# A gated recurrence with two half-states: beta and v spread in other TensorE tile shapes, and a new order of TensorE's work

## The chip, the core and the metric

The kernel is one program on one core of a Trainium2 chip. The metric is the device time of one execution in microseconds (us). Everything the program does counts: a projection stage, the recurrence that is changed here, and the feed-forward and attention stages behind it.

## What is computed

The input is 32 sequences of 512 tokens and 256 features. The changed part is the first layer's recurrence, for 32 sequences and 8 heads, each with a 32x32 state S:

```python
def step(S, inp):
    k, v, q, beta = inp
    kn = k / (jnp.linalg.norm(k, axis=-1, keepdims=True) + 1e-06)
    retrieved = jnp.einsum('bhij,bhj->bhi', S, kn)
    delta = v - retrieved
    S = jnp.tanh(beta[..., None] * S + delta[..., None] * kn[..., None, :])
    Sq = jnp.einsum('bhij,bhj->bhi', S, q)
    out = Sq * jax.nn.silu(Sq)
    return (S, out)
```

It runs 512 times, and each step needs the state of the one before. The layers behind it (a feed-forward with routed tokens, a causal attention, the feed-forward again) are the same in both kernels.

## The kernel before

`scan_phase` holds the recurrence. The state is cut into two halves, u = 0 and 1, each a tile of 128 partitions by 1024 columns in f32, with two buffers (`par`). For each half and step:

- `front` (TensorE): two matmuls (L222) spread beta from a few rows of the tile `rows` to 128x1024 in the PSUM tile `acc`; one matmul (L225) spreads v into `ret`; four matmuls (L228), each giving 32 output partitions, subtract the retrieval from it.
- VectorE: L292 multiplies `acc` by the state (signal `scaled_ready`), L294 masks `ret` into `dm` (signal `delta_ready`).
- `back` (TensorE): four f32 matmuls (L246) add the outer products of `kr` and `dm` to `acc`. It waits for both signals of VectorE.
- ScalarE: `squash` (L307) writes tanh of `acc` as the new state.
- `readout` (TensorE, L236): four matmuls, each giving 32 output partitions, of the new state with q. ScalarE copies them out (`copy_out`, L311).

The order on TensorE is written out by hand in `steps`: readout(0), back(0), front(1), readout(1), front(0) of the next step, back(1). The loop body holds 16 steps; `pe.Fori` runs it 31 times and a last copy follows, in which the last step has no front(0) of a next step. VectorE goes half 0, half 1. ScalarE goes squash(0), copy_out(0), copy_out(1), squash(1).

A matmul's operands occupy partitions, and by their number and place a part of TensorE's array: beta comes in two sets of 12 rows at partitions 64 and 96, v in 48 rows at partition 0, the outer products use 64 rows at 0 and 64 at 64 with 128 output partitions, retrieval and readout use 128 rows and 32 output partitions.

GpSimd prepares `kz`, `qz` and `kr` of eight steps ahead of them (`expand`), SyncE loads chunks and rows and stores the results.

Of the kernel before, what the change touches and what calls it, by code (L numbers as in the profile page):

```python
# [13 lines left out]
ALU = mybir.AluOpType  # L14
# [35 lines left out]
def scan_phase(nc, kT, qT, kN, vR, bR, cell, T):  # L50
# [3 lines left out]
    TC, TS = 32, 8  # L54
    with ExitStack() as ctx:
# [24 lines left out]
        ret = ps("ret", [P, 2, 512])  # L80
        sq = ps("sq", [P, 2, 512])

        consts_made, masks_done = map(sem, ("s_cmade", "s_masks"))
        state_ready = [sem(f"s_state{u}") for u in (0, 1)]
        beta_ready = [sem(f"s_beta{u}") for u in (0, 1)]
        scaled_ready = [sem(f"s_scaled{u}") for u in (0, 1)]
# [14 lines left out]
        NS = T // TS  # L101
# [3 lines left out]
        @block.sync  # L105
        def _(sp):
            def load_chunk(c, r):
                now = bass.ds(c * TC, TC)
                sp.dma_start(kbuf[:, r], kT[:, :, now]).then_inc(loaded[r], 16)
                sp.dma_start(qbuf[:, r], qT[:, :, now]).then_inc(loaded[r], 16)  # L110
                for z in range(4):
                    sp.dma_start(krow[32 * z:32 * z + 32, r], kN[now].rearrange("t (u z) (r j) -> r t u z j", u=2, j=32)[:, :, :, z]
                                 ).then_inc(loaded[r], 16)

            def load_rows(m, e):
                now = bass.ds(m * TS, TS)
                sp.dma_start(rows[0:48, e, :, :, 0:256], vR[:, now].rearrange("r t u c -> r (t u) c")).then_inc(rows_loaded[e], 16)
                for w in (0, 1):
                    sp.dma_start(rows[64 + 32 * w:76 + 32 * w, e].rearrange("k t u c -> k (t u c)"),
                                 bR[w, :, now].rearrange("k t u c -> k (t u c)")).then_inc(rows_loaded[e], 16)  # L120

            def store(m, e):
                for c in range(8):
                    sp.dma_start(cell[bass.ds(m * TS, TS), :, c].rearrange("t u p i -> p t u i"),
                                 qo[c::8, e, :, :, 32 * c:32 * c + 32]).then_inc(stored[e], 16)

            def after(m, e, rows_ahead, chunk):

                sp.wait_ge(ret_ready[1], m * TS + TS)
                if rows_ahead:  # L130
                    load_rows(m + 2, e)
                if chunk is not None:
                    sp.wait_ge(expanded, m * EX + 2 * EX)
                    load_chunk(*chunk)
                for u in (0, 1):
                    sp.wait_ge(sq_copied[u], m * TS + TS + 1)
                store(m, e)

            load_chunk(0, 0)
            load_rows(0, 0)  # L140
            load_rows(1, 1)
            load_chunk(1, 1)
            with nc.allow_non_contiguous_dma(reason="one column"):
                sp.dma_start(qlast[:], qT[:, :, T:T + 1]).then_inc(last_loaded, 16)
            with sp.Fori(0, NS // 8 - 1) as n:
                for k in range(8):
                    after(n * 8 + k, k % 2, True, (n * 2 + 2 + k // 4, k // 4) if k % 4 == 2 else None)
            for m in range(NS - 8, NS):
                after(m, m % 2, m + 2 < NS, None)
            for u in (0, 1):  # L150
                sp.wait_ge(sq_copied[u], T + 2)
            for c in range(8):
                sp.dma_start(cell[T:T + 1, :, c].rearrange("t u p i -> p t u i"),
                             qo[c::8, 0, 0:1, :, 32 * c:32 * c + 32]).then_inc(stored[0], 16)
            sp.wait_ge(stored[0], STORES * (NS // 2 + 2))
            sp.wait_ge(stored[1], STORES * (NS // 2 + 1))

        @block.gpsimd
        def _(pool):
# [16 lines left out]
            select(col4[:], [[32, 4], [4, 8]], 3, -1, ALU.is_ge, 0.0)  # L176
            for s in range(3):
                pool.wait_ge(consts_made, 11 + 3 * s)
                select(spread_v[:].rearrange("p (z c q) -> p z c q", z=4, c=8), [[-12, 4], [0, 8], [-1, 4]], -4 * s, 1, ALU.not_equal, 1.0)
                for w in (0, 1):  # L180
                    if w:
                        pool.wait_ge(consts_made, 13 + 3 * s)
                    select(spread_b[:].rearrange("p (q j) -> p q j", q=4), [[-1, 4], [0, 32]], -64 - 32 * w - 4 * s, 1, ALU.not_equal, 1.0)
            pool.wait_ge(masks_done, 3)

            def expand(m, r, k, e):
# [26 lines left out]
        def _(pe):  # L213
            pe.sem_inc(outer_ready[1], AHEAD)
            pe.wait_ge(consts_made, CONSTS)

            def front(u, t, par, e, k):

                pe.wait_ge(state_ready[u], t + 1)
                for w in (0, 1):  # L220
                    b = 64 + 32 * w
                    mm = nc.tensor.matmul(acc[:, u, 512 * w:512 * w + 512], spread_b[b:b + 12], rows[b:b + 12, e, k, u],  # L222
                                          start=True, stop=False, skip_group_check=True)
                mm.then_inc(beta_ready[u], 1)
                nc.tensor.matmul(ret[:, u, 0:256], spread_v[0:48], rows[0:48, e, k, u, 0:256],  # L225
                                 start=True, stop=False, skip_group_check=True)
                for z in range(4):
                    mm = nc.tensor.matmul(ret[32 * z:32 * z + 32, u, 0:256], kz[:, e, k, 4 * u + z], state[:, par, u, 256 * z:256 * z + 256],  # L228
                                          start=False, stop=True, skip_group_check=True)
                mm.then_inc(ret_ready[u], 1)  # L230
# [6 lines left out]
                                          start=True, stop=True, skip_group_check=True)  # L237
                mm.then_inc(sq_ready[u], 1)

            def back(u, t, e, k):  # L240
                pe.wait_ge(scaled_ready[u], t + 1)
                pe.wait_ge(delta_ready[u], t + 1)
                for a in (0, 1):
                    for w in (0, 1):
                        z = 2 * w + a
                        mm = nc.tensor.matmul(acc[:, u, 256 * z:256 * z + 256], kr[64 * w:64 * w + 64, e, k, u, a],  # L246
                                              dm[64 * w:64 * w + 64, u], start=False, stop=True, skip_group_check=True)
                mm.then_inc(outer_ready[u], 1)
# [6 lines left out]
            def steps(n, last=False):  # L255
                for s in range(2 * TS):
                    t = n * 2 * TS + s
                    e, k, par = s // TS, s % TS, s % 2
                    readout(0, t, par, lambda g: qz[:, e, k, g])
                    back(0, t, e, k)  # L260
                    front(1, t, par, e, k)
                    readout(1, t, par, lambda g: qz[:, e, k, g])
                    if not (last and s == 2 * TS - 1):
                        s2 = (s + 1) % (2 * TS)
                        if s2 % TS == 0:
                            arrive((n * 2 + (s + 1) // TS), n + (s + 1) // (2 * TS), s2 // TS)
                        front(0, t + 1, s2 % 2, s2 // TS, s2 % TS)
                    back(1, t, e, k)

            arrive(0, 0, 0)  # L270
            front(0, 0, 0, 0, 0)
            with pe.Fori(0, NS // 2 - 1) as n:
                steps(n)
            steps(NS // 2 - 1, last=True)
# [6 lines left out]
        def _(dve):  # L281
            for u in (0, 1):
                nc.vector.memset(state[:, 0, u], 0.0).then_inc(state_ready[u], 1)
            dve.wait_ge(consts_made, CONSTS)
            nc.vector.tensor_reduce(rowaq[:].rearrange("p a q -> p (a q)"), row4[:].rearrange("p a q w c -> p (a q) (w c)"), AX_X, ALU.add).then_inc(masks_done, 1)
            nc.vector.tensor_reduce(colm[:], col4[:].rearrange("p z c -> p c z"), AX_X, ALU.add).then_inc(masks_done, 1)
# [14 lines left out]
        @block.scalar  # L301
        def _(act):
            credit(act, [(stored[0], STORES), (stored[1], STORES), (sq_copied[0], 1), (sq_copied[1], 1)])

            def squash(u, t, par):
                act.wait_ge(outer_ready[u], t + 1 + (AHEAD if u else 0))
                nc.scalar.activation(state[:, 1 - par, u], acc[:, u], ACT.Tanh).then_inc(state_ready[u], 1)  # L307

            def copy_out(u, t, e, k):
                act.wait_ge(sq_ready[u], t + 1)  # L310
                nc.scalar.copy(qo[:, e, k, u], sq[:, u, 0:256]).then_inc(sq_copied[u], 1)  # L311

            with act.Fori(0, NS // 2) as n:
                for s in range(2 * TS):
                    t = n * 2 * TS + s
                    e, k, par = s // TS, s % TS, s % 2
                    squash(0, t, par)
                    if k == 0:
                        act.wait_ge(stored[e], n * STORES + STORES)
                    copy_out(0, t, e, k)  # L320
                    copy_out(1, t, e, k)
                    squash(1, t, par)
            act.wait_ge(stored[0], STORES * (NS // 2 + 1))
            for u in (0, 1):
                copy_out(u, T, 0, 0)

def done(n, k=1, per=1):
# [1555 lines left out]
```

## Time and profile before

| | before |
|---|---|
| median of 3 runs | 8817.15 us (8813.82 to 8826.52) |
| the profiled execution | 8834.49 us, its span 8832.7 us |
| recurrence in that profile | about 950 to 3945 us |
| VectorE busy over the span | 4747.4 us (54%) |
| ScalarE busy over the span | 3811.8 us (43%) |
| GpSimd busy over the span | 3211.5 us (36%) |

The page gives the busy time of each engine and cuts the span into 40 slices of 221 us. The granted clock is that of TensorE, where 1.0 is 2.4 GHz and 0.5 is 1.2 GHz. A row of the timeline gives start, duration, engine, line, operation, the tile that is written and those that are read, the shapes and how many instructions were merged; in brackets stands the idle time ahead of it and what ended that. The end of a matmul is modelled, so distances between starts are the safer measure.

### The profile page before, as it was taken

The page shows a single profiled execution, that of the slowest core. Times are in us where ns is not written, and L with a number is a line of the kernel's source. Part 1 is how long each engine was busy: PE and PEld are TensorE (multiplying, and loading weights), DVE is VectorE, ACT ScalarE, POOL GpSimd, SP SyncE. Part 2 cuts the span into 40 slices and gives each one's busy share as a digit, 9 for nine tenths or more (in the row PEclk, how much of TensorE's full clock was granted, in tenths as well). Part 3 has the DMA queues.
Part 4 walks back from the last instruction along what each step waited for, and adds up shares of the span by engine and source line. Part 5 has one row for each costly group of instructions (what it writes and reads, how often), then busy time and mean ns, then how long its engine had stood idle before and what let it go on. Part 6 is the DMA issues. An engine that isn't in the chain of part 4 may idle for free. (4 is left out here: it accounts for less than half of the span.)

```text
span 8832.7 us, 154339 instructions
## 1 busy us (share of the span) xinstructions
PE 7436.5 (84%) x53480; PEld 3865.9 (44%) x53480; DVE 4747.4 (54%) x7434; ACT 3811.8 (43%) x5937; POOL 3211.5 (36%) x2914
## 2 busy tenths in 40 slices
PE   6777699999999999986654997889999999763699
PEld 3444344444444444434434664533333333331666
DVE  4665355555555555545554114667777777664411
ACT  3444344444444444444431113446666666544011
POOL 0000666666666665643330340012222222231043
PEclk9999899999999999997775899989999999876599
DMA  7666432222332222213320113643333333242011
GB/s 105 147 142 138 63 50 35 39 39 35 45 49 35 40 40 35 39 31 100 105 91 0 59 56 125 207 121 83 86 83 83 86 81 85 76 135 65 23 57 45
DMA packets 1263563, 653.31 MB, mean 74 GB/s; under 512 B 665328, under 2 KB 1244656, under 8 KB 1261680
## 3 DMA queue, kind: packets, MB, share of 16 engines
q1 hardware_dynamic: 1244784, 597.57, 30.8%
q0 software_dynamic: 18432, 50.36, 1.8%
q8 instruction: 310, 5.08, 0.2%
q14 instruction: 37, 0.30, 0.0%
HBM read 360.63 MB, written 285.54 MB: 73 GB/s over the span
## 5 line engine op out<-in xcount | busy, mean ns | idle before, releaser
L292 DVE TENSOR_TENSOR acc<-acc,state 128x1024 f32<-128x1024 f32 x1024 | 1262.1, 1233 | 1454.6 <-PE acc L222 1454.6
L307 ACT ACTIVATE state<-acc 128x1024 f32<-128x1024 f32 x1024 | 1049.2, 1025 | 1526.1 <-PE acc L246 1526.1
L1764 DVE TENSOR_REDUCE atmx<-atqp 128x2 f32<-128x1024 f32 x1024 | 1252.1, 1223 | 404.6 <-PE atqp L1683 350.5
L1818 ACT ACTIVATE atal<-atkp 128x512 f32<-128x512 f32 x2048 | 1114.1, 599 | 681.3 <-PE atkp L1692 679.9
L246 PE MATMUL acc<-dm,kr 64*128 64x256 f32 x8192 | 1206.4, 414 | 0.5 <-DVE dm L294 0.5
L192 POOL TENSOR_SCALAR kz<-kbuf,negq 128x512 f32<-128x512 f32 x256 | 648.6, 2534 | 1078.0 <-PE acc L246 1055.1
L246 PEld LDWEIGHTS acc<-dm,kr 64*128 64x128 f32 x8192 | 728.9, 192 | 494.6 <-issue 441.2
L236 PE MATMUL sq<-state,qz 128*32 128x256 f32 x8192 | 669.0, 400 | 159.9 <-issue 159.9
L198 POOL TENSOR_SCALAR kr<-krow,rowaq 128x512 f32<-128x512 f32 x512 | 792.8, 1603 | 0.0
L1662 POOL TENSOR_SCALAR_AFFINE_SELECT atlow<-atal 128x512 f32<-128x512 f32 x512 | 325.8, 636 | 1212.3 <-ACT atal L1818 1212.3
L1692 PE MATMUL atkp<-atqk 99*128 99x512 bf16 x2048 | 692.6, 387 | 53.5 <-DMA atqk<-atrow 3.6
L228 PE MATMUL ret<-state,kz 128*32 128x256 f32 x8192 | 671.5, 400 | 0.0
L1683 PE MATMUL atqp<-atqk 96*128 96x512 bf16 x2048 | 619.6, 384 | 24.3 <-DMA atqk<-qk_dram 20.3
L194 POOL TENSOR_SCALAR qz<-qbuf,headq 128x512 f32<-128x512 f32 x256 | 521.2, 2036 | 0.0
L222 PE MATMUL acc<-rows,spread_b 12*128 12x512 bf16 x2048 | 406.6, 394 | 79.4 <-POOL kr L198 79.4
L311 ACT COPY qo<-sq 128x256 f32<-128x256 f32 x1026 | 379.3, 370 | 165.6 <-PE sq L236 165.6
L294 DVE TENSOR_TENSOR dm<-ret,colm 128x256 f32<-128x256 f32 x1024 | 424.0, 414 | 4.8
L236 PEld LDWEIGHTS sq<-state,qz 128*32 128x32 f32 x8192 | 219.0, 112 | 430.9 <-issue 347.2
L1704 PE MATMUL atpo<-atal,atone 128*32 128x512 f32 (+3 forms) x4096 | 382.3, 445 | 1.2 <-ACT atal L1818 1.0
L1692 PEld LDWEIGHTS atkp<-atqk 99*128 99x128 bf16 x2048 | 156.4, 96 | 467.5 <-ACT atal L1818 356.8
L164 POOL MEMSET headq<- 128x4 f32 x1 | 0.1, 101 | 890.4 <-POOLq L32 890.4
L222 PEld LDWEIGHTS acc<-rows,spread_b 12*128 12x128 bf16 x2048 | 96.6, 91 | 478.3 <-issue 280.3
(316 smaller groups left out, 10769.4 us busy)
## 6 DMA issues: line engine op xcount, KB each, us to landing
qk_dram<-prparts SPq DMA_DIRECT2D x384, 128.0 KB
atqk<-qk_dram SPq DMA_DIRECT2D x256, 192.0 KB, 2.9
atqk<-qk_dram SPq DMA_DIRECT2D x256, 128.0 KB, 2.8
v_rows_dram<-parts SPq DMA_DIRECT2D x32, 768.0 KB, 4.2
b_rows_dram<-parts SPq DMA_DIRECT2D x32, 768.0 KB, 6.7
rows<-v_rows_dram SPq DMA_DIRECT2D x64, 384.0 KB
rows<-b_rows_dram SPq DMA_DIRECT2D x128, 192.0 KB
xt<-in_L_attn_a_x_dram SPq DMA_DIRECT2D x32, 512.0 KB, 7.2
```

The source lines that it names most:

```text
L192: nc.gpsimd.tensor_scalar(kz[:, e, :, :, q::4], kbuf[:, r, :, at].rearrange("p (g c) t -> p t g c", c=8), negq[:, q:q + 1], None, ALU.mult ...
L194: nc.gpsimd.tensor_scalar(qz[:, e, :, :, 8 * q:8 * q + 8], qbuf[:, r, :, at].rearrange("p (g c) t -> p t g c", c=8), headq[:, q:q + 1], No ...
L198: nc.gpsimd.tensor_scalar(kr[:, e, :, :, a, 32 * q:32 * q + 32], krow[:, r, at], rowaq[:, a, q:q + 1], None, ALU.mult).then_inc(expanded, 1)
L228: mm = nc.tensor.matmul(ret[32 * z:32 * z + 32, u, 0:256], kz[:, e, k, 4 * u + z], state[:, par, u, 256 * z:256 * z + 256], start=False, s ...
L236: mm = nc.tensor.matmul(sq[32 * z:32 * z + 32, u, 0:256], weights(4 * u + z), state[:, par, u, 256 * z:256 * z + 256], start=True, stop=Tr ...
L246: mm = nc.tensor.matmul(acc[:, u, 256 * z:256 * z + 256], kr[64 * w:64 * w + 64, e, k, u, a], dm[64 * w:64 * w + 64, u], start=False, stop ...
L292: nc.vector.tensor_tensor(acc[:, u], acc[:, u], state[:, par, u], ALU.mult).then_inc(scaled_ready[u], 1)
L307: nc.scalar.activation(state[:, 1 - par, u], acc[:, u], ACT.Tanh).then_inc(state_ready[u], 1)
L1683: mm = nc.tensor.matmul(qp[:, c % 2, s], qk[0:R3, r, 0, h, qb * P:qb * P + P], qk[0:R3, r, 1, h, :], start=True, stop=True)
L1692: nc.tensor.matmul(kp[:, w % 2], qk[0:R3 + 3, r, 1, h, kb * P:kb * P + P], qk[0:R3 + 3, r, 0, h, :], start=True, stop=True).then_inc(k_don ...
L1764: nc.vector.tensor_reduce(mx[:, e, 0, 2 * c:2 * c + 2], qp[:, c % 2], AX_X, ALU.max, negate=True).then_inc(mx_done, 1)
L1818: nc.scalar.activation(al[:, s, h], kp[:, w % 2], ACT.Exp).then_inc(ex_done, 1)
```

## The change

The rows that spread beta move to partitions 0 to 11 and 64 to 75, those of v to 12 to 59. The beta matmuls read 64 rows each, from partition 0 and from 64. The v matmul becomes four, each of 128 rows and 32 output partitions. Since these read rows that no load fills, VectorE clears the tile once and SyncE's first load waits for that. The order on TensorE becomes: outer products of half 0, beta, v, retrieval and readout of half 1, outer products of half 1, beta, v, retrieval and readout of half 0 of the next step. ScalarE's order follows: squash(0), copy_out(1), squash(1), copy_out(0) of the next step.

```diff
             def load_rows(m, e):
                 now = bass.ds(m * TS, TS)
-                sp.dma_start(rows[0:48, e, :, :, 0:256], vR[:, now].rearrange("r t u c -> r (t u) c")).then_inc(rows_loaded[e], 16)
+                sp.dma_start(rows[12:60, e, :, :, 0:256], vR[:, now].rearrange("r t u c -> r (t u) c")).then_inc(rows_loaded[e], 16)
                 for w in (0, 1):
-                    sp.dma_start(rows[64 + 32 * w:76 + 32 * w, e].rearrange("k t u c -> k (t u c)"),
+                    sp.dma_start(rows[64 * w:64 * w + 12, e].rearrange("k t u c -> k (t u c)"),
                                  bR[w, :, now].rearrange("k t u c -> k (t u c)")).then_inc(rows_loaded[e], 16)
...
             load_chunk(0, 0)
+            sp.wait_ge(rows_cleared, 2)
             load_rows(0, 0)
...
-            def front(u, t, par, e, k):
+            def spread_beta(u, t, e, k):
 
                 pe.wait_ge(state_ready[u], t + 1)
                 for w in (0, 1):
-                    b = 64 + 32 * w
-                    mm = nc.tensor.matmul(acc[:, u, 512 * w:512 * w + 512], spread_b[b:b + 12], rows[b:b + 12, e, k, u],
+                    mm = nc.tensor.matmul(acc[:, u, 512 * w:512 * w + 512], spread_b[64 * w:64 * w + 64], rows[64 * w:64 * w + 64, e, k, u],
                                           start=True, stop=False, skip_group_check=True)
                 mm.then_inc(beta_ready[u], 1)
-                nc.tensor.matmul(ret[:, u, 0:256], spread_v[0:48], rows[0:48, e, k, u, 0:256],
-                                 start=True, stop=False, skip_group_check=True)
+
+            def retrieve(u, t, par, e, k):
+
+                for z in range(4):
+                    nc.tensor.matmul(ret[32 * z:32 * z + 32, u, 0:256], spread_v[:, 32 * z:32 * z + 32], rows[:, e, k, u, 0:256],
+                                     start=True, stop=False, skip_group_check=True)
                 for z in range(4):
...
-            def back(u, t, e, k):
+            def outer(u, t, e, k):
...
-                    readout(0, t, par, lambda g: qz[:, e, k, g])
-                    back(0, t, e, k)
-                    front(1, t, par, e, k)
+                    outer(0, t, e, k)
+                    spread_beta(1, t, e, k)
+                    retrieve(1, t, par, e, k)
                     readout(1, t, par, lambda g: qz[:, e, k, g])
+                    outer(1, t, e, k)
                     if not (last and s == 2 * TS - 1):
                         s2 = (s + 1) % (2 * TS)
-                        if s2 % TS == 0:
-                            arrive((n * 2 + (s + 1) // TS), n + (s + 1) // (2 * TS), s2 // TS)
-                        front(0, t + 1, s2 % 2, s2 // TS, s2 % TS)
-                    back(1, t, e, k)
+                        e2, k2 = s2 // TS, s2 % TS
+                        if k2 == 0:
+                            arrive((n * 2 + (s + 1) // TS), n + (s + 1) // (2 * TS), e2)
+                        spread_beta(0, t + 1, e2, k2)
+                        retrieve(0, t + 1, 1 - par, e2, k2)
+                        readout(0, t + 1, 1 - par, lambda g: qz[:, e2, k2, g])
...
             for u in (0, 1):
                 nc.vector.memset(state[:, 0, u], 0.0).then_inc(state_ready[u], 1)
+            for e in (0, 1):
+                nc.vector.memset(rows[:, e], 0.0).then_inc(rows_cleared, 1)
...
                     squash(0, t, par)
-                    if k == 0:
-                        act.wait_ge(stored[e], n * STORES + STORES)
-                    copy_out(0, t, e, k)
                     copy_out(1, t, e, k)
                     squash(1, t, par)
+                    s2 = (s + 1) % (2 * TS)
+                    e2, k2 = s2 // TS, s2 % TS
+                    if k2 == 0:
+                        act.wait_ge(stored[e2], (n + (s + 1) // (2 * TS)) * STORES + STORES)
+                    copy_out(0, t + 1, e2, k2)
```

The constants that GpSimd writes into `spread_v` and `spread_b` follow the new partitions.

## Rows read from the trace of the kernel before

**Rows 1.** The page: TensorE's busy time, and its granted clock by slice.

```profile
PE 7436.5 (84%) x53480; PEld 3865.9 (44%) x53480; DVE 4747.4 (54%) x7434; ACT 3811.8 (43%) x5937; POOL 3211.5 (36%) x2914
...
PEclk9999899999999999997775899989999999876599
```

**Rows 2.** The timeline of one undisturbed step, 2000.6 to 2006 us.

```profile
2000.62 0.64 PE L236 MATMUL sq<-state,qz 128*32 128x256 f32 x8
...
2001.19 1.13 PE L246 MATMUL acc<-dm,kr 64*128 64x256 f32 x8
...
2002.26 0.39 PE L222 MATMUL acc<-rows,spread_b 12*128 12x512 bf16 x2
2002.37 1.02 ACT L307 ACTIVATE state<-acc 128x1024 f32<-128x1024 f32 x1 [0.61 <-PE acc L246]
...
2002.58 0.28 PE L225 MATMUL ret<-rows,spread_v 48*128 48x256 bf16 x1
...
2002.79 0.64 PE L228 MATMUL ret<-state,kz 128*32 128x256 f32 x8
...
2003.24 0.61 PE L236 MATMUL sq<-state,qz 128*32 128x256 f32 x8
...
2003.79 0.39 PE L222 MATMUL acc<-rows,spread_b 12*128 12x512 bf16 x2
...
2004.22 1.23 DVE L292 TENSOR_TENSOR acc<-acc,state 128x1024 f32<-128x1024 f32 x1
...
2004.89 1.13 PE L246 MATMUL acc<-dm,kr 64*128 64x256 f32 x8
...
2005.36 0.41 DVE L294 TENSOR_TENSOR dm<-ret,colm 128x256 f32<-128x256 f32 x1
2005.95 0.16 PEld L236 LDWEIGHTS sq<-state,qz 128*32 128x32 f32 x8 [0.33 <-issue]
```

**Rows 3.** The same timeline in windows of 0.1 us: parts of two groups.

```profile
2001.94 0.38 PE L246 MATMUL acc<-dm,kr 64*128 64x256 f32 x2
...
2003.03 0.40 PE L228 MATMUL ret<-state,kz 128*32 128x256 f32 x4
```

**Rows 4.** The timeline of the last step, half 1, which no front(0) follows.

```profile
3942.55 0.39 PE L222 MATMUL acc<-rows,spread_b 12*128 12x512 bf16 x2
...
3942.97 1.23 DVE L292 TENSOR_TENSOR acc<-acc,state 128x1024 f32<-128x1024 f32 x1 [2.25 <-PE acc L222]
...
3943.53 0.61 PE L236 MATMUL sq<-state,qz 128*32 128x256 f32 x8
...
3944.12 0.41 DVE L294 TENSOR_TENSOR dm<-ret,colm 128x256 f32<-128x256 f32 x1
...
3944.68 1.13 PE L246 MATMUL acc<-dm,kr 64*128 64x256 f32 x8 [0.53 <-DVE dm L294]
```

**Rows 5.** Beta's matmuls by their line: duration least/median/most, first and last start.

```profile
L222 PE MATMUL acc<-rows,spread_b x2048: 384/385/605, 951.1 to 3942.5; 12*128 12x512 bf16 x187
```

**Rows 6.** The waits of TensorE, 950 to 3950 us: total, times, longest.

```profile
PE sq L236 <- issue: 159.9, 30, 6.8
```

**Rows 7.** The timeline around the end of one loop body, 2074 to 2085 us.

```profile
2074.22 1.14 PE L246 MATMUL acc<-dm,kr 64*128 64x256 f32 x8
...
2079.31 1.08 PE L236 MATMUL sq<-state,qz 128*32 128x256 f32 x8 [3.95 <-issue]
...
2085.05 0.39 PE L222 MATMUL acc<-rows,spread_b 12*128 12x512 bf16 x2
```

**Rows 8.** Windows of 100 us, core 0: busy times, then granted clock, DMA share, GB/s.

```profile
300.00:400.00 100.00, 78.81 (x254) 42.89 (x253) 59.72 (x95) 47.25 (x54) 0.00 (x0) 0.98 0.60 138
...
4800.00:4900.00 100.00, 81.41 (x379) 80.77 (x379) 28.08 (x93) 0.00 (x0) 12.52 (x15) 0.50 0.13 38
```

**Rows 9.** The timeline ahead of the recurrence, 893 to 922 us.

```profile
893.40 0.91 DVE L283 MEMSET state<- 128x1024 f32 x1 [0.16 <-issue]
...
917.79 1.33 SPq L117 DMA_DIRECT2D rows<-v_rows_dram  x1
...
921.24 2.46 POOL L192 TENSOR_SCALAR kz<-kbuf,negq 128x512 f32<-128x512 f32 x1 [22.93 <-DMA krow<-kN_dram]
```

More of the change, by code:

```diff
@@ L81, in scan_phase @@
         sq = ps("sq", [P, 2, 512])
-        consts_made, masks_done = map(sem, ("s_cmade", "s_masks"))
+        consts_made, masks_done, rows_cleared = map(sem, ("s_cmade", "s_masks", "s_rclear"))
         state_ready = [sem(f"s_state{u}") for u in (0, 1)]
@@ L178, in _ @@
                 pool.wait_ge(consts_made, 11 + 3 * s)
-                select(spread_v[:].rearrange("p (z c q) -> p z c q", z=4, c=8), [[-12, 4], [0, 8], [-1, 4]], -4 * s, 1, ALU.not_equal, 1.0)
+                select(spread_v[:].rearrange("p (z c q) -> p z c q", z=4, c=8), [[-12, 4], [0, 8], [-1, 4]], -12 - 4 * s, 1, ALU.not_equal, 1.0)
                 for w in (0, 1):
@@ L182, in _ @@
                         pool.wait_ge(consts_made, 13 + 3 * s)
-                    select(spread_b[:].rearrange("p (q j) -> p q j", q=4), [[-1, 4], [0, 32]], -64 - 32 * w - 4 * s, 1, ALU.not_equal, 1.0)
+                    select(spread_b[:].rearrange("p (q j) -> p q j", q=4), [[-1, 4], [0, 32]], -64 * w - 4 * s, 1, ALU.not_equal, 1.0)
             pool.wait_ge(masks_done, 3)
@@ L258, in steps @@
                     e, k, par = s // TS, s % TS, s % 2
-                    readout(0, t, par, lambda g: qz[:, e, k, g])
-                    back(0, t, e, k)
-                    front(1, t, par, e, k)
+                    outer(0, t, e, k)
+                    spread_beta(1, t, e, k)
+                    retrieve(1, t, par, e, k)
                     readout(1, t, par, lambda g: qz[:, e, k, g])
+                    outer(1, t, e, k)
                     if not (last and s == 2 * TS - 1):
                         s2 = (s + 1) % (2 * TS)
-                        if s2 % TS == 0:
-                            arrive((n * 2 + (s + 1) // TS), n + (s + 1) // (2 * TS), s2 // TS)
-                        front(0, t + 1, s2 % 2, s2 // TS, s2 % TS)
-                    back(1, t, e, k)
+                        e2, k2 = s2 // TS, s2 % TS
[4 more added lines that the diff above has]
+                        readout(0, t + 1, 1 - par, lambda g: qz[:, e2, k2, g])
             arrive(0, 0, 0)
-            front(0, 0, 0, 0, 0)
+            spread_beta(0, 0, 0, 0)
+            retrieve(0, 0, 0, 0, 0)
+            readout(0, 0, 0, lambda g: qz[:, 0, 0, g])
             with pe.Fori(0, NS // 2 - 1) as n:
@@ L311, in copy_out, with steps @@
                 nc.scalar.copy(qo[:, e, k, u], sq[:, u, 0:256]).then_inc(sq_copied[u], 1)
-            with act.Fori(0, NS // 2) as n:
+            def steps(n):
                 for s in range(2 * TS):
@@ L317, in _ @@
                     squash(0, t, par)
-                    if k == 0:
-                        act.wait_ge(stored[e], n * STORES + STORES)
-                    copy_out(0, t, e, k)
                     copy_out(1, t, e, k)
                     squash(1, t, par)
-            act.wait_ge(stored[0], STORES * (NS // 2 + 1))
-            for u in (0, 1):
-                copy_out(u, T, 0, 0)
+                    s2 = (s + 1) % (2 * TS)
[3 more added lines that the diff above has]
+                    copy_out(0, t + 1, e2, k2)
+            act.wait_ge(stored[0], STORES)
+            copy_out(0, 0, 0, 0)
+            with act.Fori(0, NS // 2) as n:
+                steps(n)
+            copy_out(1, T, 0, 0)
 def done(n, k=1, per=1):
```

## The prediction

> **What bounds the kernel now.** I read the page first. TensorE is busy for 84% of the span, and its granted clock stands at 8 or 9 tenths in the slices of the recurrence [rows 1]. That does not say what one step waits for, so the next view is the timeline of one undisturbed step [rows 2]. The reader is to follow the starts on TensorE: the readout of half 0 begins at 2000.62 and that of the next step at 2005.95, so a step takes 5.33 us. Between them the eleven groups of matmuls stand end to end. ScalarE's tanh (L307) ends at 3.39 us past 2000, and the beta that needs it starts at 3.79, when the readout before it is through. VectorE's mask (L294) ends at 5.77, and the outer products of that half come only after the next readout. So TensorE is the bound of a step, and no other engine is.
>
> How full is it? The retrieval starts at 2002.79 and the readout at 2003.24: 0.45 us for eight instructions of one shape. From a readout to beta, which has another shape, it is 0.55, from readout to outer products 0.57. A change of shape thus costs some 0.11 us. The same number comes from the two bf16 groups: beta (512 columns) to v is 0.32, v (256 columns) to retrieval 0.21, so 256 columns cost 0.11 and each of the two has 0.10 left [rows 2]. The outer products take 1.06 to 1.07 to whatever follows, a change included, so about 0.96 without one.
>
> In a step I count nine changes of shape: readout to outer products, to beta, to v, to retrieval; readout to beta, to v, to retrieval, to outer products, to readout. That is some 1.0 of 5.33 us.
>
> The third view is the ends of the loop bodies. TensorE waits 30 times for nothing that the profile names, 159.9 us in all [rows 6]. At one of them the next readout comes 5.09 us after the outer products instead of 1.06, and then 5.74 us pass up to the next beta of half 0, which takes 3.17 in the undisturbed step [rows 2, 7]. All steps together: 2991.4 us from the first beta to the last [rows 5], less 511 steps of 5.33 and the 3.80 from beta of half 0 to beta of half 1, leaves 264 us, 8.8 for each of the 30.
>
> **The change part by part.**
>
> *Fewer changes of shape.* Beta now has the 64-row shape of the outer products that stand ahead of it, v that of retrieval and readout behind it. Four changes are left, five go: 5 x 0.11 = 0.55 us of TensorE time in a step.
>
> *Four matmuls for one v.* Four instructions on four sets of 32 outputs can run side by side: of the retrieval's eight, the second four start 0.24 us after the first four [rows 3], for f32. In bf16, v's 256 columns cost 0.11 [rows 2]. I bound the four by 0.11 and 0.24, against 0.11 before: 0 to 0.13 more per half. If they ran one after another it would be 0.43.
>
> *TensorE alone* would then need, for one half, 0.96 (outer products) + 0.32 (beta with a change of shape behind it) + 0.11 to 0.24 (v) + 0.45 (retrieval) + 0.57 (readout with a change) = 2.41 to 2.54 us, or 4.8 to 5.1 for a step.
>
> *The new order.* This decides. Before, between beta of half 0 and its outer products there stood v and the retrieval of that half, the outer products of the other half, and a readout: from 2003.79 to the outer products 5.33 us after those at 2001.19, thus at 2006.52, 2.73 us. VectorE needed less: it starts on the scaling 0.43 us after beta starts, on the mask 1.14 later, and that takes 0.41 [rows 2]. Now the other half's outer products stand ahead of beta. What is left as cover is v, retrieval and readout of the same half, 0.32 + 0.11 to 0.24 + 0.45 + 0.57 = 1.45 to 1.58 us from the start of beta. VectorE is done only after 0.43 + 1.14 + 0.41 = 1.98.
>
> The trace of before has this very case once: in its last step no front(0) stands between the readout and the outer products of half 1. Beta starts at 3942.55, the scaling at 3942.97, the mask at 3944.12, the outer products at 3944.68, after 0.53 us of idle that the mask ends [rows 4]. So from beta to outer products it is 2.13 us, of which 0.15 lie between the end of the mask and TensorE's first matmul. In the changed kernel both halves of every step look like this. Nothing else is queued behind the waiting instruction that TensorE could do first: it takes its matmuls in order, and beta of the other half stands behind it.
>
> So a half costs 2.13 + 0.96 = 3.09 us, a step 6.18. Against 5.33 that is 0.85 us more, and over 512 steps **+435 us**. Both savings above are inside the wait and return nothing. Serial v matmuls (0.43) would be covered too, since the readout would be through at 1.77 of 2.13, and the last retrieval at 0.32 + 0.43 + 0.24 + 0.40 = 1.39 [rows 2, 3], before the mask wants it at 1.57.
>
> *Is anything else late?* Tanh of a half starts 1.18 us after its outer products start (2001.19 to 2002.37) and takes 1.02, so the state is there after 2.20; its beta comes 3.09 + 0.96 = 4.05 after those outer products. VectorE is busy 1.64 of each 3.09 us. ScalarE's copy of the other half's readout falls between two tanh. GpSimd and SyncE get a longer step for the same work. These cost nothing; each has over half a microsecond of slack in a half.
>
> *The ends of the loop bodies.* Before, the outer products of half 1 stood last in the body, now the readout of half 0 does, and the outer products, which would have waited anyway, stand first. After outer products without their change of shape (0.96) TensorE stood until 2079.31, 4.13 us [rows 7]. Behind the readout (0.43 of matmuls) the same stop lets outer products start at 4.56, against 2.13 - 0.92 = 1.2 without it (0.92 is from beta to the readout). That is 3.36 lost instead of 5.09 - 1.06 = 4.03: 0.7 less, 30 times, **-21 us**. The slow piece behind it lost 5.74 - 3.17 = 2.57 us; the waits for VectorE should hide a part of that, which I leave in the range (0 to -30 us). The loop body also grows by 6 matmuls in 54 a step; I give the fetch no more time, and up to +40 us in the range.
>
> *The clearing of `rows`.* VectorE writes 1024 f32 columns in 0.91 us [rows 9]; twice 8192 bf16 elements are at most 8 x 0.91 x 2 = 15 us, from 894.3 to 909. The first load of rows is issued at 917.79, and GpSimd begins at 921.24 when krow has landed [rows 9]. Hidden; if krow did not take so long, it would cost up to 10 us once.
>
> *The other loads.* They carry the same bytes to other partitions, nothing.
>
> *Sum.* 8834.5 (the profiled execution, 1.8 above its span) + 435 - 21 = 9248. The profiled execution stood 17.3 above the median of the runs, so 9231; I say **9230 us**.
>
> **The rivals.**
>
> *TensorE stays the bound (faster).* The mechanism: the wait for VectorE closes, because the scaling can start earlier once beta follows the outer products without a change of shape, or TensorE's own work is longer than I read it. It decides once VectorE's 2.13 us fall under TensorE's 1.45 to 1.58 of cover. A step would be 4.8 to 5.1 us, 512 x (-0.25 to -0.51) = -128 to -261 us: 8556 to 8689. For it speaks that TensorE is the bound of every step today; against it the last step, where the same order leaves 0.53 us idle [rows 4]. 6%.
> The Trainium skill, "TensorEngine Tiling (Array Packing)", section Key Properties, says that a change of the tiling mode, not merely of the tile, drains TensorE; by that rule alone the five changes that go would be won and this rival would be the result. The 0.10 to 0.12 us found in rows 2 at each change agree with the rule, and the wait for VectorE is why I do not take it for the time.
>
> *Beta's two matmuls run one after the other (slower still).* In the 64-row shape they might not run side by side. Then scaling starts 0.21 us later (512 columns), 1024 x 0.21 = +215 us: 9445. Against it: the outer products have that shape, and the last two of them start together (one row of two instructions lasts as long as one, 0.38) [rows 3]. 4%.
>
> *The clock (much slower).* TensorE now stands idle for about 0.5 of 3.09 us. At 1.2 GHz its own work would take twice 2.4, 4.8 us a half, 9.6 a step: 512 x (9.6 - 6.18) = 1750 us beyond the forecast, 10980, if always so. In the projection stage TensorE is busy 79% with a clock of 0.98, at 4800 us it is busy 81% with a clock of 0.50, there with the weight load busy as long as the matmuls [rows 8]. In the recurrence weight loads take far less than the matmuls, as in the former, so full loss is 2%, and a loss on a few per cent of the steps, +30 to +90 us, another 5%.
>
> *The change does not do what it says*, for instance the shapes cost the same as before: then the wait of 2.13 us stays, and only the change between outer products and beta comes back: 2.13 + 1.07 = 3.2 us a half, a step of 6.4, 9340. 3%.
>
> **How the numbers follow.** The forecast has 80%. Its own uncertainty is 0.05 us in each of 1024 halves (50 us), the ends of the bodies (-30 to +40), and the clock on a few steps: 9140 to 9330, which is the range; what lies outside is the faster rival, beta in series, and the full loss of clock. A measurement of this kernel can tell about 0.2% (18 us) from no change. Slower by more than that 93%, within it 1%, faster 6%.
>
> **What would show it.** In the profile after, from one beta of a half to its outer products 2.1 us, and to the other half's beta 0.96 more; ahead of the outer products of both halves an idle time of about 0.5 us that the mask ends, some 1000 times; the recurrence about 3400 us long instead of 2994; TensorE's busy share in it lower; no idle of 0.23 us ahead of v's weights. Right in its parts but wrong in the sum would be a step of 6.2 us with other losses at the ends of the bodies. Wrong would be outer products that start less than 1.7 us after beta, or a granted clock below 0.9 in the stretch.

## The result, and the profile after

| | before | after |
|---|---|---|
| median | 8818.86 us (4 runs) | 9205.78 us (4 runs, 9182.05 to 9207.59) |
| ratio after / before | | 1.0432 (95% interval 1.0413 to 1.0450) |
| span of the profiled execution | 8832.7 us | 9205.9 us |
| first to last beta matmul | 951.1 to 3942.5 [rows 5] | 948.7 to 4319.4 us |

The changed kernel is 4.3% slower; 9230 was forecast. The page of the changed kernel answers to [rows 1]: TensorE is busy for less time, not more, in a longer span.

```profile
PE 7167.2 (78%) x56552; PEld 3992.1 (43%) x56552; DVE 4762.9 (52%) x7436; ACT 3866.3 (42%) x5937; POOL 3209.8 (35%) x2914
...
PEclk9998999999999999999776599999999999966599
```

The timeline of an undisturbed stretch of it, from one group of outer products (L250) to the next but one. It answers to [rows 2, 4]; L303 is the scaling, L305 the mask, L229 the v matmuls, L232 the retrieval, L240 the readout.

```profile
2400.06 0.41 PE L222 MATMUL acc<-rows,spread_b 64*128 64x512 bf16 x2
...
2400.40 0.29 PE L229 MATMUL ret<-rows,spread_v 128*32 128x256 bf16 x4
...
2400.51 1.23 DVE L303 TENSOR_TENSOR acc<-acc,state 128x1024 f32<-128x1024 f32 x1 [1.53 <-PE acc L222]
2400.52 0.60 PE L232 MATMUL ret<-state,kz 128*32 128x256 f32 x8
...
2400.95 0.61 PE L240 MATMUL sq<-state,qz 128*32 128x256 f32 x8
...
2401.65 0.41 DVE L305 TENSOR_TENSOR dm<-ret,colm 128x256 f32<-128x256 f32 x1
...
2402.21 1.13 PE L250 MATMUL acc<-dm,kr 64*128 64x256 f32 x8 [0.65 <-DVE dm L305]
...
2403.14 0.41 PE L222 MATMUL acc<-rows,spread_b 64*128 64x512 bf16 x2
...
2405.30 1.14 PE L250 MATMUL acc<-dm,kr 64*128 64x256 f32 x8 [0.65 <-DVE dm L305]
```

Read it by starts. Beta to outer products is 2.15 us, outer products to the other half's beta 0.93, together 3.09 us a half, 6.18 a step (the four halves from 2399.12 to 2411.47 take 12.35, so 6.175 a step). TensorE is through with the readout 0.65 us before it may go on, and what ends that idle time is VectorE's mask. The single wait of [rows 4] now stands in 973 of the 1024 halves, as the waits of TensorE over the recurrence show (total, times, longest):

```profile
PE acc L250 <- DVE dm L305: 631.3, 973, 0.7
PE acc L250 <- issue: 184.4, 30, 7.9
```

The second row answers to [rows 6]: the stops at the ends of the loop bodies are still 30. From the first beta to the last it is 4319.4 - 948.7 = 3370.7 us, against 2991.4 before: +379.3. The undisturbed steps give 511 x (6.175 - 5.33) = +432. What is lost at the ends fell: 3370.7 - 511 x 6.175 - 3.1 = 212 us, against 264, so -52. The two make +380. The start of the recurrence (2.4 us earlier) and the stages behind it (3.7 us shorter) make the rest of the 373 us between the two spans.

### The profile page after: what moved, and what is told of

It reads as the page before. It is cut to its first block and busy times, and to the rows that moved or that the text cites. A ratio compares the mean times of both kernels' runs of the same rounds, so it can differ in the third digit from the quotient of the medians.

```text
span 9205.9 us, 160485 instructions
## 1 busy us (share of the span) xinstructions
PE 7167.2 (78%) x56552; PEld 3992.1 (43%) x56552; DVE 4762.9 (52%) x7436; ACT 3866.3 (42%) x5937; POOL 3209.8 (35%) x2914
## 5 line engine op out<-in xcount | busy, mean ns | idle before, releaser
L303 DVE TENSOR_TENSOR acc<-acc,state 128x1024 f32<-128x1024 f32 x1024 | 1262.0, 1232 | 1826.0 <-PE acc L222 1826.0
L250 PE MATMUL acc<-dm,kr 64*128 64x256 f32 x8192 | 1193.6, 408 | 815.7 <-DVE dm L305 631.3
L318 ACT ACTIVATE state<-acc 128x1024 f32<-128x1024 f32 x1024 | 1048.6, 1024 | 1584.2 <-PE acc L250 1584.2
L250 PEld LDWEIGHTS acc<-dm,kr 64*128 64x128 f32 x8192 | 796.8, 191 | 1291.2 <-DVE acc L303 1084.8
L232 PE MATMUL ret<-state,kz 128*32 128x256 f32 x8192 | 633.1, 386 | 0.0
L240 PE MATMUL sq<-state,qz 128*32 128x256 f32 x8192 | 632.2, 384 | 0.0
L222 PE MATMUL acc<-rows,spread_b 64*128 64x512 bf16 x2048 | 428.9, 384 | 79.7 <-POOL kr L199 79.7
L305 DVE TENSOR_TENSOR dm<-ret,colm 128x256 f32<-128x256 f32 x1024 | 424.2, 414 | 0.0
L240 PEld LDWEIGHTS sq<-state,qz 128*32 128x32 f32 x8192 | 251.5, 112 | 205.3 <-issue 15.3
L229 PE MATMUL ret<-rows,spread_v 128*32 128x256 bf16 x4096 | 303.6, 286 | 0.0
```

The source lines that it names most:

```text
L240: mm = nc.tensor.matmul(sq[32 * z:32 * z + 32, u, 0:256], weights(4 * u + z), state[:, par, u, 256 * z:256 * z + 256], start=True, stop=Tr ...
L303: nc.vector.tensor_tensor(acc[:, u], acc[:, u], state[:, par, u], ALU.mult).then_inc(scaled_ready[u], 1)
```

## The experiments

The theory: in every timeline here TensorE's matmuls stand in the order of the program, and what it does between asking VectorE for something and needing the answer covers VectorE's time. In the new order VectorE's work between beta and the outer products of the same half has only that half's v, retrieval and readout as cover, and TensorE waits for it. The new shapes save time by themselves. The rivals: TensorE, or its instructions, is the bound of the changed kernel; the shapes save nothing; VectorE limited the kernel before as well.

**The order alone.** The old shapes are put back into the changed kernel (the loads of the rows and the constants follow them back to the old partitions; the clearing stays):

```diff
                 for w in (0, 1):
-                    mm = nc.tensor.matmul(acc[:, u, 512 * w:512 * w + 512], spread_b[64 * w:64 * w + 64], rows[64 * w:64 * w + 64, e, k, u],
+                    b = 64 + 32 * w
+                    mm = nc.tensor.matmul(acc[:, u, 512 * w:512 * w + 512], spread_b[b:b + 12], rows[b:b + 12, e, k, u],
...
-                for z in range(4):
-                    nc.tensor.matmul(ret[32 * z:32 * z + 32, u, 0:256], spread_v[:, 32 * z:32 * z + 32], rows[:, e, k, u, 0:256],
+                nc.tensor.matmul(ret[:, u, 0:256], spread_v[0:48], rows[0:48, e, k, u, 0:256],
```

> The new order of TensorE's work with the old tile shapes of beta and v (rows at partitions 64 and 96, v in one matmul of 48 rows). Theory (VectorE's chain from beta to the outer products is exposed and sets the step): that chain stays at 2.13 us, and the change of shape between outer products and beta comes back (1.06 instead of 0.93 from the start of one to the other), so a half takes 3.20 instead of 3.09 and the kernel stands at 9206 + 1024 x 0.11 = about 9320 us. The two other changes of shape that come back lie inside the wait and cost nothing. Rival (TensorE is the bound): each of five changes of shape costs 0.11 us a step, 9206 + 282 less the three v matmuls that go, about 9470 us.

Measured: 9333.38 us, 1.0576 of before (1.0559 to 1.0594). Its timeline, of one half (here L223 is beta):

```profile
2400.01 1.13 PE L250 MATMUL acc<-dm,kr 64*128 64x256 f32 x8 [0.53 <-DVE dm L305]
...
2401.08 0.39 PE L223 MATMUL acc<-rows,spread_b 12*128 12x512 bf16 x2
...
2403.21 1.14 PE L250 MATMUL acc<-dm,kr 64*128 64x256 f32 x8 [0.53 <-DVE dm L305]
```

The half takes 3.20 us: 1.07 from outer products to beta and 2.13 on to the next outer products, both as expected. The order alone costs 5.8%. Of the changes of shape that come back only the one ahead of each beta counts: 2 x 0.11 us in 512 steps are 113 us, and the two kernels lie 127 us apart. The others are inside the wait, whose idle time is 0.53 here instead of 0.65.

**The shapes alone.** The changed kernel's shapes, TensorE's order (and ScalarE's) as before:

```diff
+                    readout(0, t, par, lambda g: qz[:, e, k, g])
                     outer(0, t, e, k)
                     spread_beta(1, t, e, k)
                     retrieve(1, t, par, e, k)
                     readout(1, t, par, lambda g: qz[:, e, k, g])
-                    outer(1, t, e, k)
                     if not (last and s == 2 * TS - 1):
...
                         spread_beta(0, t + 1, e2, k2)
                         retrieve(0, t + 1, 1 - par, e2, k2)
-                        readout(0, t + 1, 1 - par, lambda g: qz[:, e2, k2, g])
+                    outer(1, t, e, k)
```

> The new tile shapes with the order of before: readout(0), outer(0), beta, v, retrieval and readout of half 1, beta, v and retrieval of half 0 of the next step, outer(1). Theory (shapes save TensorE time, the order alone costs): six changes of shape a step instead of nine, and four v matmuls take 0.12 us as one did 0.11; adding the distances measured so far, 0.57 + 0.93 + 0.34 + 0.12 + 0.43 + 0.55 + 0.34 + 0.12 + 0.57 + 1.06 = 5.03 us a step instead of 5.33, the wait for VectorE covered again: 8819 - 512 x 0.30 = about 8665 us. Rival (shapes save nothing, the change-of-shape cost was read wrongly): 8819. A third way: beta of half 0 now comes 2.37 us after the outer products of half 0 began, and its tanh is there after 2.20 and the signal's way, so ScalarE could become the bound and take back up to 0.1 us a step (50 us).

Measured: 8626.55 us, 0.9778 (0.9764 to 0.9791). Its timeline on TensorE, one step:

```profile
2400.64 0.64 PE L240 MATMUL sq<-state,qz 128*32 128x256 f32 x8
2401.21 1.13 PE L250 MATMUL acc<-dm,kr 64*128 64x256 f32 x8
2402.18 0.38 PE L222 MATMUL acc<-rows,spread_b 64*128 64x512 bf16 x2
2402.49 0.29 PE L229 MATMUL ret<-rows,spread_v 128*32 128x256 bf16 x4
2402.61 0.60 PE L232 MATMUL ret<-state,kz 128*32 128x256 f32 x8
2403.04 0.60 PE L240 MATMUL sq<-state,qz 128*32 128x256 f32 x8
...
2405.62 0.64 PE L240 MATMUL sq<-state,qz 128*32 128x256 f32 x8
```

A step is 4.98 us instead of 5.33, and the savings are seen at their places: v to retrieval 0.12 instead of 0.21, the outer products to beta 0.97 instead of 1.07 [rows 2]. It came out 38 us under the expectation, of which 0.05 us a step (26 us) are distances that differ a little from those of the changed kernel (beta to v 0.31 for 0.34, outer products to beta 0.97 for 0.93, and others). ScalarE was not late: the readout to beta is 0.54, and no matmul waits for tanh.

**v in one matmul of 64 rows**, in the order of before:

```diff
-                for z in range(4):
-                    nc.tensor.matmul(ret[32 * z:32 * z + 32, u, 0:256], spread_v[:, 32 * z:32 * z + 32], rows[:, e, k, u, 0:256],
+                nc.tensor.matmul(ret[:, u, 0:256], spread_v[0:64], rows[0:64, e, k, u, 0:256],
```

> As the shapes-only kernel with the order of before, but v in one matmul of 64 rows and 128 output partitions (the rows of beta in it meet zero weights). The number of changes of shape is the same, six; the one between beta and v moves behind v. From beta to retrieval 0.21 + 0.22 = 0.43 us instead of 0.34 + 0.12 = 0.46: theory 0.06 us a step less than the shapes-only kernel, if tanh is not late by then: 8635 to 8665 us. Rival (four v matmuls are a cost of their own): it would be faster by over 0.1 us a step, below 8615.

Measured: 8632.70 us (0.977 to 0.9797 of before), 6 us above the shapes-only kernel and within the intervals of both. The expected gain of 0.06 us a step did not come, since beta to retrieval already took 0.43 in the shapes-only kernel and not 0.46; nor did the rival's. Both ways have six changes of shape, and four v matmuls cost no more than one. The Trainium skill, "TensorE: Matmul & The Clock Gate", section Measured speedup vs the span model, gives matmuls on distinct column groups the time of one plus some 4 ns for each further one. This case agrees: by the rows above the four v matmuls take 0.12 us to the next group, and one took 0.11 by the estimate from [rows 2].

**VectorE's scaling cut to half**, in the changed kernel and in the one before:

```diff
-                    nc.vector.tensor_tensor(acc[:, u], acc[:, u], state[:, par, u], ALU.mult).then_inc(scaled_ready[u], 1)
+                    nc.vector.tensor_tensor(acc[:, u, 0:512], acc[:, u, 0:512], state[:, par, u, 0:512], ALU.mult).then_inc(scaled_ready[u], 1)
```

> The changed kernel, with VectorE's scaling on 512 of the 1024 columns of acc alone (the other columns are left unscaled; only the time is of use). Theory: the scaling ends 0.6 us earlier, the mask then starts when the retrieval is through, 1.14 us after beta starts, instead of 1.59, so outer products start 1.70 us after beta instead of 2.15: a step is 0.9 us shorter, and the kernel takes 9206 - 512 x 0.9 = about 8745 us. TensorE's own work (1.46 us from beta to outer products) is still not the end. Rival (TensorE, or its fetch of instructions, is the bound): no change, 9206.

> The kernel before, with VectorE's scaling on 512 of the 1024 columns of acc alone (the other columns are left unscaled; only the time is of use): the same edit that took 0.88 us a step off the changed kernel. Theory (in the order of before VectorE's chain is covered by the other half's outer products, and TensorE is the bound): no change, 8825 within 0.3%. Rival (VectorE's chain limits the kernel before as well, the new order only adds to it): 0.5 to 0.9 us a step less, 8360 to 8570.

Measured: the changed kernel with it 8809.97 us, 0.9982 of before (0.9972 to 0.9991), so 4.3% off; the kernel before with it 8827.13 us, 0.9999 (0.9989 to 1.0010). The same edit takes 396 us from one and nothing from the other. The timeline of the first:

```profile
2399.76 0.63 PE L250 MATMUL acc<-dm,kr 64*128 64x256 f32 x4
...
2400.19 0.41 PE L222 MATMUL acc<-rows,spread_b 64*128 64x512 bf16 x2
...
2400.64 0.70 DVE L303 TENSOR_TENSOR acc<-acc,state 128x512 f32<-128x512 f32 x1 [1.53 <-PE acc L222]
...
2401.34 0.42 DVE L305 TENSOR_TENSOR dm<-ret,colm 128x256 f32<-128x256 f32 x1
...
2401.91 1.13 PE L250 MATMUL acc<-dm,kr 64*128 64x256 f32 x8 [0.22 <-DVE dm L305]
```

Outer products come 1.72 us after beta (1.70 expected), still released by the mask, and a step is 5.30. The total is 65 us above the expectation. The steps are 13 us of that (0.875 us less instead of 0.9), and the ends of the loop bodies most of the rest: its beta matmuls span 2971.2 us, less 511 x 5.30 and 2.65 leaves 260, or 8.7 at each of the 30 ends, while the sum had left them at the changed kernel's 7.1.

**Each readout twice**, in the changed kernel:

```diff
                 pe.wait_ge(sq_copied[u], t + 1)
+                for z in range(4):
+                    nc.tensor.matmul(sq[32 * z:32 * z + 32, u, 0:256], weights(4 * u + z), state[:, par, u, 256 * z:256 * z + 256],
+                                     start=True, stop=True, skip_group_check=True)
```

> The changed kernel with each readout computed twice (0.43 us more of matmuls between beta and outer products of every half). Theory: the extra work goes into TensorE's wait for VectorE (0.65 us), so an undisturbed step stays at 6.18 us; only the slow pieces behind the ends of the loop bodies, in which TensorE does not wait, and the longer loop body add something, up to 50 us in all: 9206 to 9256. Rival (TensorE is the bound): 1024 x 0.43 = 440 us more, 9646.

Measured: 9190.72 us, 1.0416 (1.0399 to 1.0433), the same as without it (1.0413 to 1.0450). The 9206 to 9256 us expected were missed on the low side by 15 us: the undisturbed half is 3.09 in both, and from the first beta to the last it is 3359.8 us against 3370.7, so 11 us lie in the ends of the loop bodies, whose stops are shorter here. One half of its timeline (L253 is the outer products, L243 the second readout):

```profile
2400.37 0.60 PE L240 MATMUL sq<-state,qz 128*32 128x256 f32 x8
...
2400.80 0.60 PE L243 MATMUL sq<-state,qz 128*32 128x256 f32 x8
...
2401.63 1.13 PE L253 MATMUL acc<-dm,kr 64*128 64x256 f32 x8 [0.22 <-DVE dm L308]
```

0.43 us of real matmuls went in and the idle time fell from 0.65 to 0.22. That 8208 more matmul instructions (64760 against 56552) add no time is the plainest evidence that TensorE is not the bound after the change. It also speaks against a longer loop body as the cause.

**Beta ahead of the other half's outer products.** The shapes and the four changes of shape are kept, the cover is put back:

```diff
+                    spread_beta(1, t, e, k)
                     outer(0, t, e, k)
-                    spread_beta(1, t, e, k)
                     retrieve(1, t, par, e, k)
                     readout(1, t, par, lambda g: qz[:, e, k, g])
-                    outer(1, t, e, k)
...
                         spread_beta(0, t + 1, e2, k2)
+                    outer(1, t, e, k)
+                    if not (last and s == 2 * TS - 1):
                         retrieve(0, t + 1, 1 - par, e2, k2)
                         readout(0, t + 1, 1 - par, lambda g: qz[:, e2, k2, g])
```

> The changed kernel's shapes and its four changes of shape a step, but beta of one half ahead of the outer products of the other: beta(1), outer(0), retrieval(1), readout(1), beta(0), outer(1), retrieval(0), readout(0). Theory: the other half's outer products (0.96 us) stand between beta and its own outer products again and cover VectorE. TensorE's own work is 0.21 + 1.06 + 0.12 + 0.43 + 0.55 = 2.37 us a half. Outer products then begin 2.64 us after their beta at the earliest (the mask waits for the retrieval), which the order allows, and beta must wait for tanh of its half, outer products to state 2.35, which with 0.21 makes 2.56 a half, 5.12 us a step: 8819 - 512 x 0.21 = about 8710 us, with TensorE waiting some 0.2 us for tanh ahead of each beta. Rival (what makes the changed kernel slow is its shapes or its longer loop body, not the cover): it stays near 9200.

Measured: 8596.10 us, 0.9742 (0.9729 to 0.9756), faster than both kernels. Shapes and length of the loop body are those of the changed kernel, so neither is what makes that one slow. One half of its timeline (L319 is tanh):

```profile
2400.07 1.09 PE L250 MATMUL acc<-dm,kr 64*128 64x256 f32 x8
...
2401.20 1.02 ACT L319 ACTIVATE state<-acc 128x1024 f32<-128x1024 f32 x1 [0.94 <-PE acc L250]
...
2401.64 0.61 PE L240 MATMUL sq<-state,qz 128*32 128x256 f32 x8
...
2402.28 0.10 PEld L222 LDWEIGHTS acc<-rows,spread_b 64*128 64x128 bf16 x2 [0.51 <-ACT state L319]
2402.28 0.39 PE L222 MATMUL acc<-rows,spread_b 64*128 64x512 bf16 x2
...
2402.51 1.09 PE L250 MATMUL acc<-dm,kr 64*128 64x256 f32 x8
```

A half is 2.44 us, a step 4.87. No wait for VectorE is left; beta starts 0.06 us after tanh ends and 0.64 after the readout began, where a change of shape alone makes it 0.54, so the loop outer products, tanh, beta (1.13 + 1.02 + 0.06 + 0.23 = 2.44) is what sets the half. The expectation had the same limit at 2.56: it took about 1.18 from outer products to tanh and 0.15 from tanh to beta, which are 1.13 and 0.06. That 0.12 us a half is why 8596 was measured where 8710 was expected.

**Longer loop bodies**, in that kernel:

```diff
-            with pe.Fori(0, NS // 2 - 1) as n:
-                steps(n)
-            steps(NS // 2 - 1, last=True)
+            with pe.Fori(0, NS // 8 - 1) as n:
+                for h in range(4):
+                    steps(n * 4 + h)
+            for h in range(NS // 2 - 4, NS // 2):
+                steps(h, last=h == NS // 2 - 1)
```

That is the body of 64 steps; with `NS // 4` and 2 it has 32.

> The kernel with beta ahead of the other half's outer products, with 32 steps in TensorE's loop body instead of 16 (15 rounds of the loop, so 14 jumps back instead of 30). Theory (each jump back costs TensorE a stop and a slow piece at the lower clock behind it, 9.2 us in all by that kernel's trace: 2766 us from the first beta to the last, less 511 steps of 4.87, over 30): 16 x 9.2 = 147 us less, about 8450. Rival (the stops come with the amount of instructions fetched, whether or not there is a jump): 30 stops remain, 8596.

> As before it, with 64 steps in the body (7 rounds, 6 jumps back). Theory: 24 x 9.2 = 221 us less than with 16 steps, about 8375, if straight instructions are fetched as fast as they run. Rival: 8596; or a part of the gain, if the longer code makes stops of its own.

Measured: 8465.27 us with 32 steps (0.9564 to 0.9596), 8393.32 with 64 (0.9483 to 0.9515), 131 and 203 us less than with 16, where 147 and 221 were expected. The recurrence itself shortened as expected, from 2766.1 us (first beta to last) to 2615.0 and 2544.2, 151 and 222 less; but it began at 954.0 and 954.6 us instead of 946.8. With 32 steps the first write of the state is 6.9 us later already, so that lies in the stage in front; what made it longer was not tried. The stops in the waits of TensorE, of the three kernels with 16, 32 and 64 steps (total, times, longest):

```profile
PE acc L222 <- issue: 203.8, 30, 8.0
```

```profile
PE acc L222 <- issue: 86.1, 14, 8.2
```

```profile
PE acc L222 <- issue: 34.1, 6, 7.9
```

There is one for each jump back of the loop, of 5.7 to 6.8 us in the mean (204/30, 86/14, 34/6), whatever the body. The last kernel is 5.0% faster than the one before the change.

## Why the prediction was right, and where it missed

- *TensorE is the bound before.* Shown from two sides: half of the scaling away changes nothing there (0.9989 to 1.0010), and 0.35 us a step less on TensorE, in the same order, makes the kernel 2.2% faster.
- *Beta to outer products 2.13 us, as in the last step* [rows 4]. Measured 2.15. VectorE starts 0.45 after beta for 0.43; the rest is equal.
- *Outer products to beta 0.96 without a change of shape.* Measured 0.93. The half is 3.09 as forecast, and its term, +435, is 432.
- *Both savings lie inside the wait and return nothing.* This holds for three of the five changes of shape that went: more work for TensorE in the wait costs nothing. The other two, one ahead of each beta, stand outside it, and did return 127 us (9333.38 against 9205.78). The sum had them all the same, in its 0.96 from outer products to beta; only the sentence was wrong. So the order costs 5.8%, and the shapes take 1.4% of that back.
- *TensorE's own half 2.41 to 2.54.* In the shapes-only kernel a step is 4.98, with six changes of shape; in the beta-first kernel 4.87 with tanh as the limit, and 2.34 a half for TensorE alone (2.44 less the 0.10 of waiting). That is a little under the range.
- *The signs.* They came, with the idle time at 0.65 instead of about 0.5, but for one: no idle of 0.23 us ahead of v's weights was to be left. It is 0.42 (the weight loads of v wait 445.9 us in 1024 waits), as the change of shape between beta and v is still there. The sum had counted that change.
- *The ends of the loop bodies, -21 us.* This is the step that failed: it was -52. The sum said that each stop would lose 0.7 us less because the wait for VectorE falls into it, and left the slow piece behind it at its old price. The profile shows the reverse. The stops were 159.9/30 = 5.3 us and are 184.4/30 = 6.15, of which 0.65 would be idle anyway, so 5.5: nothing gained. The slow piece went from 8.8 - 5.3 = 3.5 to 7.1 - 5.5 = 1.6 us. The timeline behind one stop of the changed kernel shows how:

```profile
1057.34 2.08 PE L250 MATMUL acc<-dm,kr 64*128 64x256 f32 x8 [7.37 <-issue]
...
1061.74 1.14 PE L250 MATMUL acc<-dm,kr 64*128 64x256 f32 x8
...
1064.83 1.13 PE L250 MATMUL acc<-dm,kr 64*128 64x256 f32 x8 [0.66 <-DVE dm L305]
```

  From 1057.3 to 1061.5 us the granted clock is 0.50, which is 1.2 GHz, and there TensorE fills the time that VectorE needs: there is no wait ahead of 1061.74, and the half takes 4.40 us instead of 3.09, 1.31 more, not twice as much. In the kernel before the slow piece had no idle time to eat. The starts of beta behind all 30 stops agree. After the change the next distance between two of them is 0.3 to 1.4 us too long, and those behind it are undisturbed. Before it, the next one is up to 1.2 us too long, and in 13 of the 30 the one behind that loses another 1.6 to 3.1. The prediction left this part to the range, as 0 to -30, and not to the value; it came to -31, at its edge.
- *The clearing of `rows`, at most 15 us, hidden.* It is two pieces of 3.47 us that end at 900.0, and the first load of rows starts at 914.88; the recurrence's first beta came 2.4 us earlier than before.
- *The clock.* 0.97 in the recurrence, 0.95 before: TensorE's shorter busy share did not lower it. The windows of the two kernels over nearly the whole recurrence, the changed one first (columns as in [rows 8]):

```profile
950.00:4300.00 3350.00, 2538.85 (x30498) 1417.33 (x30487) 1583.47 (x2034) 1418.83 (x2033) 1886.54 (x1012) 0.97 0.24 35
```

```profile
950.00:3940.00 2990.00, 2828.96 (x27599) 1299.72 (x27601) 1584.05 (x2045) 1370.89 (x2043) 1887.87 (x1013) 0.95 0.27 39
```

TensorE is busy 76% there instead of 95%, VectorE works the same 1584 us. The result lies 24 us under the forecast: 31 from the loop ends, 3 from the steps, 2 from the earlier start and 4 from the stages behind, less 15, since the changed kernel's profiled execution (9207.6) stands 1.8 above its median where that of before stood 17.3 above.

## What to carry to other kernels

When two halves of a recurrence share an engine, what one half's work does is cover the other half's round through the other engines; before work is reordered to save changes of shape, add up what stands between a step's request and its use, and compare it with the round. The first or last step of a loop can show a planned order already, as it did here, since a neighbour is missing there. And when the cover is put back, savings that had been swallowed appear: kernels with the same shapes were 4.3% slower in one order and 2.6% faster in another, which differ only in where beta's pair of matmuls stands in each half.

## What was not expected of the hardware

- The loop's jump back costs TensorE a stop of 5 to 7 us in the mean and slow matmuls behind it that lose 1.6 to 3.5 us, 7 to 9 us in all (the granted clock is 0.50 from 2079.3 to 2085.0 us before the change and from 1057.3 to 1061.5 after it); 30 of them were 3% of the kernel. With 64 steps in the body there were no further stops between the jumps. The mean length of the stops varied between kernels (4.8 us with the readouts doubled, 6.8 with beta first); why was not tried.
- 12 rows at partitions 64 and 96 cost a change of shape against 64-row matmuls (1.07 us from outer products to beta, 0.93 to 0.97 with 64 rows), so the rows that a matmul uses make a change, and the operands' type does not: f32 outer products and bf16 beta of one shape follow each other without it. Whether the number of rows or their place does it, no run separates.
- A matmul released by ScalarE whose turn has come starts 0.06 us after the activation's end; one released by VectorE's mask started 0.15 us after it.
